# Attention values over four quadrants of TensorE, expert chunks laid out by routing counts, and expert weight halves made early

**Profile.** How to read it: one execution, slowest core, us unless ns; L and a number is a source line. 1 busy time by engine, 2 the same in 40 slices (tenths; PEclk the granted TensorE clock), 3 DMA queues, 4 the chain that set the end, 5 groups by cost and what they waited for, 6 DMA issues and landing times.

```text
span 5132.4 us, 140622 instructions
## 1 busy us (share of the span) xinstructions
PE 4601.3 (90%) x55208; PEld 4171.8 (81%) x55208; DVE 3398.0 (66%) x6200; ACT 2752.9 (54%) x6763; POOL 2055.5 (40%) x2131
## 2 busy tenths in 40 slices
PE   8999999999866659888888893899999999999997
PEld 7888888888765658778887883788898989898996
DVE  4656555656422237777787783787878787778786
ACT  5766666766522226566565562455454545455453
POOL 2222221222000015566666677344454545444455
PEclk9999999999888879888898896999999999999998
DMA  5555555555477676666665662101111111111000
GB/s 150 159 155 159 154 152 147 161 149 160 137 220 231 179 235 200 185 203 204 200 182 164 198 180 74 45 23 47 36 44 60 33 45 47 61 43 31 11 22 0
DMA packets 748718, 627.04 MB, mean 122 GB/s; under 512 B 380009, under 2 KB 719361, under 8 KB 743793
## 3 DMA queue, kind: packets, MB, share of 16 engines
q1 hardware_dynamic: 575728, 510.83, 33.6%
q0 software_dynamic: 40320, 74.98, 4.6%
q10 hardware_dynamic: 132096, 33.56, 3.4%
HBM read 334.49 MB, written 296.30 MB: 123 GB/s over the span
## 4 chain that ended last, share of the span: by engine, by line
PE 79%; issue 6%; DVE 6%; DMA 4%; POOL 3%; ACTq 1%; ACT 1%; SPq 0%; DVEq 0%; POOLq 0%
PE ps_s L768 17%; PE ps_t L783 16%; PE ps_p L645 9%; PE ps_t L609 9%; PE ps_s L584 5%; PE ps_p L652 4%; PE ps_t L596 4%; PE ps_p L617 3%; PE ps_p L707 3%; PE ps_p L677 3%; DMA v_in<-v_rows 3%; PE ps_s L677 2%; PE ps_t L677 1%; POOL slot_table L1340 1%; PE ps_p L747 1%
## 5 line engine op out<-in xcount | busy, mean ns | idle before, releaser
L783 PE MATMUL ps_t<-w_high,h_high 128*128 128x256 f32 x2560 | 728.0, 284 | 3.6 <-DVE h_low L1233 3.6
L783 PE MATMUL ps_t<-w_low,h_high 128*128 128x256 f32 x2560 | 712.0, 278 | 0.0
L783 PE MATMUL ps_t<-w_high,h_low 128*128 128x256 f32 x2560 | 711.8, 278 | 0.0
L930 ACT ACTIVATE h_raw<-ps_s,b 128x512 f32<-128x512 f32 x640 | 441.7, 690 | 442.1 <-PE ps_s L768 429.3
L1423 POOL DMA_INDIRECT xg<-x_rows,tok_g x336 | 381.0, 1134 | 688.7 <-issue 687.8
L1233 DVE TENSOR_TENSOR h_low<-h_raw,h_high 128x512 fp32r<-128x512 f32 x640 | 431.5, 687 | 320.5 <-ACT h_high L933 320.5
L804 ACT ACTIVATE c_ex<-c_sc,c_max 128x64 f32<-128x64 f32 x2048 | 502.3, 334 | 94.8 <-issue 77.3
L804 ACT ACTIVATE r_ex<-r_sc,r_max 128x64 f32<-128x64 f32 x2048 | 502.7, 334 | 37.0 <-DVE r_max L1005 34.3
L999 DVE TENSOR_TENSOR r_sc<-ps_s,masks 128x1024 f32<-128x1024 f32 x128 | 156.7, 1224 | 514.9 <-PE ps_s L584 514.9
L783 PEld LDWEIGHTS ps_t<-w_high,h_high 128*128 128x128 f32 x2560 | 481.7, 188 | 13.9 <-DVE h_low L1233 6.2
L783 PEld LDWEIGHTS ps_t<-w_low,h_high 128*128 128x128 f32 x2560 | 482.8, 189 | 3.4
(11 more groups left out here) (143 smaller groups left out, 10659.3 us busy)
## 6 DMA issues: line engine op xcount, KB each, us to landing
band<-in_bands SPq DMA_DIRECT2D x64, 768.0 KB, 4.2
v_rows<-v_st SPq DMA_DIRECT2D x256, 132.0 KB, 2.4
v_in<-v_rows SPq DMA_DIRECT2D x128, 264.0 KB
x_in<-in_x SPq DMA_DIRECT2D x128, 256.0 KB, 2.8
xb_rows<-xb_st SPq DMA_DIRECT2D x256, 128.0 KB, 2.7
q_cols<-r_q SPq DMA_DIRECT2D x128, 256.0 KB, 2.4
k_cols<-r_k SPq DMA_DIRECT2D x128, 256.0 KB, 2.3
lepe_rows<-big ACTq DMA_DIRECT2D x64, 512.0 KB, 8.4
```

The lines of the kernel that those rows point to most:

```text
L783: last = nc.tensor.matmul(ps_t[:, C * i:C * i + C], x_[:, f, rows], w2_hl[par][w_][:, f, :], start=(k == 0), stop=(k == 3 * FB - 1))
L930: nc.scalar.activation(h_raw[:, f, :], ps_s[:, f % 2, :], ACT.Relu, bias=b1_sb[par][:, f:f + 1]).then_inc(relu_done, 1)
```

**Old kernel.**

- time, median of 3 (lowest to highest): 5143.05 us (5132.69 to 5154.51)
- the profiled execution's own time: 5134.11 us
- its span: 5132.4 us
- mean granted TensorE clock: 0.936
- PE busy: 4601.3 us (90%)
- DVE busy: 3398.0 us (66%)
- ACT busy: 2752.9 us (54%)
- POOL busy: 2055.5 us (40%)
- moved by DMA: 627.04 MB in 748718 packets

**Computes.**

```python
q = x @ Wq.T + bq;  k = (x @ Wk.T + bk) * scaling;  v = x @ Wv.T + bv     # x: layer-normalised
lepe = depthwise_conv_5x5(v, Wlepe) + blepe
attn_w = softmax(einsum('bhqnd,bhknd->bhnqk', qr, kr) + mask_w)            # along a row
v1 = einsum('bhnqk,bhknd->bhqnd', attn_w, vr)
attn_h = softmax(einsum('bqwnd,bkwnd->bwnqk', qr, kr) + mask_h)            # along a column
out = (einsum('bwnqk,bkwnd->bqwnd', attn_h, v1) + lepe) @ Wo.T + bo
x = x + out
# experts: T = 32768 tokens, E = 8, C = ceil(1.25 * T / E) = 5120
probs = softmax(h @ gate_w + gate_b);  idx = argmax(probs)                 # h: layer-normalised
pos = position of the token among those of its expert;  kept = pos < C
hmid = relu(buf[e] @ w1[e] + b1[e]);  ybuf = hmid @ w2[e] + b2[e]          # 256 -> 1024 -> 256
x = x + nan_to_num(ybuf[idx, pos] * prob * kept)
```

**Patch.** Three things are changed together.

1. Values: a product's output now goes to partitions of its head parity `e` instead of its line `r`, so that the 64 products of a step go round four (rows, columns) quadrants of the array, and the two lines land in different PSUM banks. v, v1, the convolution result and the output projection follow the new layout: v1 is stored as half rows (132 numbers), the convolution result is read as half rows (128 numbers), and the division by the softmax sum is two instructions instead of one.
2. Chunks: `USED` = 64 + 7 = 71 chunks. VectorE works out from the routing counts, after the last image, which expert and which slots each chunk has; GpSimd fetches slots and weights by indirect DMA with these indices. A fetch of weights whose expert is the one that the buffer holds already gets indices out of bounds.
3. Weights: in every second step of the rows stage an eighth of an expert is loaded, split on VectorE and both halves are stored to DRAM, with the biases behind them. In the expert stage a fetch takes 128 rows of 4,104 numbers (w1) and 128 rows of 4,352 numbers (w2).

```diff
+    USED = TOK // CHUNK + E - 1
+    TABLE = USED + RING
...
-        ps_o = ps_t[:, :].rearrange("p (t n) -> p t n", t=TT)[:, :, 0:VROW].rearrange(
-            "p t (n d) -> p t n d", n=HEADS)
+        ps_o = ps_t[:, :].rearrange("p (r t n) -> p t r n", r=2, t=TT)[:, :, :, 0:PARITY * VCOLS].rearrange(
+            "p t r (n d) -> p t r n d", n=PARITY)
...
-                            for e in range(2):
-                                for r in range(2):
-                                    n = 4 * c + 2 * i + e
-                                    rows = slice(64 * r, 64 * r + 64)
+                            for r in range(2):
+                                for e in range(2):
+                                    rows, heads = slice(64 * r, 64 * r + 64), slice(64 * e, 64 * e + 64)
                                     last = nc.tensor.matmul(
-                                        ps_o[rows, t, n, :], exT[rows, 2 * (2 * i + c) + t, 64 * e:64 * e + 64],
-                                        v[rows, t, :, n], start=True, stop=True)
+                                        ps_o[heads, t, r, 2 * c + i, :], exT[rows, 2 * (2 * i + c) + t, heads],
+                                        v[rows, t, e, :, 2 * c + i], start=True, stop=True)
...
+            def load_weights(u):
+                e, k = u // 8, u % 4
+                if u % 8 < 4:
+                    part = w1[e].rearrange("(c p) n -> p c n", p=P)[:, k // 2, PART * (k % 2):PART * (k % 2) + PART]
+                    sp.dma_start(w_raw[:, :], part).then_inc(w_load, 16)
...
+            def store_weights(u):
+                e, k = u // 8, u % 4
+                to = (w1_t if u % 8 < 4 else w2_t)[P * e:P * e + P, :]
+                sp.dma_start(to[:, PART * k:PART * k + PART], w_high[:, :].bitcast(F32)).then_inc(w_stored, 16)
+                sp.dma_start(to[:, HALF + PART * k:HALF + PART * k + PART], w_low[:, :].bitcast(F32)
+                             ).then_inc(w_stored, 16)
...
+                if s.valid and s.s % 2 == 1:
+                    sp.wait_ge(w_split, s.turn + 1)
+                    store_weights(s.turn)
+                    if s.turn + 1 < LAST // 2:
+                        load_weights(s.turn + 1)
...
+                if s.valid and s.s % 2 == 0:
+                    need(dve, w_load, 16 * s.turn + 16)
+                    need(dve, w_stored, 32 * s.turn)
+                    settle(dve)
+                    link(nc.vector.tensor_copy(w_high[:, :], w_raw[:, :]))
+                    nc.vector.tensor_tensor(w_low[:, :], w_raw[:, :], w_high[:, :].bitcast(F32), ALU.subtract
+                                            ).then_inc(w_split, 1)
...
-                nc.vector.tensor_tensor(
-                    dst, ps_o[:, :, :, 0:KEY_DIM],
+                for r in range(2):
+                    last = nc.vector.tensor_tensor(
+                        dst[:, :, r], ps_o[:, :, r, :, 0:KEY_DIM],
+                        by_line[:, :, r].unsqueeze(3).broadcast_to([P, TT, PARITY, KEY_DIM]), ALU.mult)
...
+            link(v.tensor_scalar(t_count[:, :], r_run[:, :], float(CAP), None, ALU.min))
...
+            v.tensor_copy(weights_of[:, :], t_expert[:, :]).then_inc(tables_ready, 1)
...
-            scatter_tokens(0, RT)
-            slots_written(IMGS - 1)
+            scatter_tokens(0, RT // 4)
+            def take_weights(n):
+                for dst, src, landed in ((w1x, w1_t, w1_load), (w2x, w2_t, w2_load)):
+                    nc.gpsimd.indirect_dma_start(
+                        out=dst[n % 2][:, :].bitcast(F32), out_offset=None, in_=src,
+                        in_offset=bass.IndirectOffsetOnAxis(ap=weights_of[:, n:n + 1], axis=0),
+                        bounds_check=E * P - 1, oob_is_err=False).then_inc(landed[n % 2], 16)
...
+            pool.wait_ge(tables_ready, 2)
+            pool.wait_ge(w_stored, 32 * (LAST // 2))
+            pool.wait_ge(b_stored, 16 * (E + 1))
+            for n in range(2):
+                take_weights(n)
+            scatter_tokens(RT // 4, RT - RT // 4)
+            slots_written(IMGS - 1)
...
-            with pool.Fori(0, E * CHUNKS // RING) as h:
-                for ring in range(RING):
-                    n = h * RING + ring
-                    par = ring % 2
-                    inverse_deviations(n + 3, 1 - par)
-
-                    pool.wait_ge(yo_ready, done(n))
-                    settle(pool)
-                    gather(h + 1, ring)
+            for n in range(USED):
+                par = n % 2
+                pool.wait_ge(y_taken, done(n))
+                take_weights(n + 2)
+                pool.wait_ge(tok_taken, done(n))
+                take_slots(n + RING)
+                if n + 3 <= USED + 1:
+                    inverse_deviations(n + 3)
+
+                pool.wait_ge(yo_ready, done(n))
+                gather(n + RING)
```

More of the change, by code:

```diff
@@ L131, in metaformer_kernel @@
     PAIRS_A_SLICE = SLICE // 2
-    assert H == W == 64 and C == 256 and CAP % CHUNK == 0 and 2 * CHUNKS % RING == 0 and E % 2 == 0
+    HALF = KC * F
+    PART = HALF // 4
+    assert E * 8 == LAST // 2
+    assert H == W == 64 and C == 256 and CAP % CHUNK == 0 and HALF == FB * C and USED % 2 == 1
     assert IMGS == IMAGES and H == LINES * STEPS and C == SLICES * SLICE
@@ L182, in metaformer_kernel @@
         r_first = sb("r_first", [P, E])
+        t_n = sb("t_n", [P, TABLE])
+        t_part = sb("t_part", [P, 1])
+        t_fill = sb("t_fill", [P, CHUNKS])
+        t_count = sb("t_count", [P, E])
+        t_over = sb("t_over", [P, E, CHUNKS])
+        t_chunks = sb("t_chunks", [P, E])
+        t_base = sb("t_base", [P, E])
+        t_from = sb("t_from", [P, TABLE, E])
+        t_expert = sb("t_expert", [P, TABLE])
+        t_row = sb("t_row", [P, TABLE])
+        t_same = sb("t_same", [P, TABLE])
+        slots_of = sb("slots_of", [P, TABLE], I32)
+        weights_of = sb("weights_of", [P, TABLE], I32)
         with ExitStack() as attention:
@@ L239, in metaformer_kernel @@
             hn = sba("hn", [P, 2, TT, C])
-            oT_sb = sba("oT_sb", [P, KC, ST])
+            oT_sb = sba("oT_sb", [P, 2, ST])
             hT_sb = sba("hT_sb", [P, KC, ST])
             lg_st = sba("lg_st", [P, 2, TT, E])
[L244 to L248, removed]
+        w1x = [sb(f"w1x{n}", [P, 2 * HALF + FB], F32R) for n in range(2)]
+        w2x = [sb(f"w2x{n}", [P, 2 * HALF + C], F32R) for n in range(2)]
+        w1_hl = [[w1x[n][:, HALF * k:HALF * k + HALF].rearrange("p (c f) -> p c f", c=KC) for k in range(2)]
+                 for n in range(2)]
+        w2_hl = [[w2x[n][:, HALF * k:HALF * k + HALF].rearrange("p (f c) -> p f c", f=FB) for k in range(2)]
+                 for n in range(2)]
+        b1_sb = [w1x[n][:, 2 * HALF:2 * HALF + FB].bitcast(F32) for n in range(2)]
+        b2_sb = [w2x[n][:, 2 * HALF:2 * HALF + C].bitcast(F32) for n in range(2)]
         xg = [sb(f"xg{n}", [P, CT, C]) for n in range(RING)]
@@ L332, in settle, with looped_chunks @@
             eng.sem_inc(passed, 1)
[L334 to L340, removed]
-            settle(eng)
-            with eng.Fori(turn, turns_end) as h:
-                for ring in range(RING):
-                    emit(base + h, ring)
-            for c in range(turns_end * RING, end):
-                emit(base + c // RING, c % RING)
+        def looped_chunks(eng, unroll, emit):
+            settle(eng)
+            with eng.Fori(0, USED // unroll) as h:
+                for k in range(unroll):
+                    emit(h, k)
+            for k in range(USED % unroll):
+                emit(USED // unroll, k)
         def token_rows(dram, q):
@@ L460, in _ @@
             load_v1(Step(0, 0))
[L462 to L467, removed]
             def by_columns(s):
@@ L483, in by_columns @@
                     need(sp, lepe_added, q.index - 1)
-                    sp.dma_start(lepe_in[:, q.par], token_rows(lepe_t, q)).then_inc(lepe_load[q.par], 16)
+                    for e in range(2):
+                        sp.dma_start(lepe_in[64 * e:64 * e + 64, q.par],
+                                     lepe_t[bass.ds(q.index * ST, ST), P * e:P * e + P].rearrange(
+                                         "(l h) c -> h l c", h=H)).then_inc(lepe_load[q.par], 16)
                 if s.valid and s.s == 3:
@@ L516, in _ @@
             load_logits(IMGS - 1)
[L519 to L560, removed]
             for n in range(2):
                 sp.wait_ge(x2_stored[n], 64 * (LAST // 2))
-                sp.wait_ge(scattered[n], 16 * CT * (E * CHUNKS // 2))
+                sp.wait_ge(scattered[n], 16 * CT * ((USED + 1 - n) // 2))
         @block.tensor
@@ L691, in by_columns @@
                     need(pe, oT_done, q.index)
-                    four_transposes(ps_p[0], o2[:, q.par]).then_inc(oT_ready, 1)
+                    for line in range(LINES):
+                        last = nc.tensor.transpose(ps_p[0][:, P * line:P * line + P], o2[:, q.par, line, :], ident[:, :])
```

(109 more changed lines are left out.)

211 lines of the change are left out of this document (103 added, 108 removed).

**Forecast.** The prediction took TensorE to bound the kernel in two of the three places changed, the rows and the experts. Its sum was 5143 - 212 - 90 - 60 + 20 + 30, about 4830 us, range 4745 to 4930.

**After the run.** Run time went down by 4.5%.

The changed kernel takes 4912.73 us, the kernel before 5140.76 us (each a median of 4): ratio 0.9549, 95% interval 0.952 to 0.9578, 228 us less. The forecast was 4830 us, 4745 to 4930: inside, near the slow end. One of the changed kernel's four executions took 12633.43 us; there is no trace of it, and its cause is open. The ratio leaves it out and the median of 4912.73 counts it; the other three have a median of 4909.97 us.

A forecast was written before the change was run, and what follows sets the result against it.

The forecast's parts named there:

- The direction: Whole kernel: faster by over 0.5%, with a chance of 0.94.
- The nine chunks of TensorE work: Experts: nine of 80 chunks fall away, all on the path, at 23.5 us each: 212 us less.
- The waits in the expert stage: Experts: at seven changes of expert two weight fetches of 4.3 MB come, partly too late: 30 us of waits in all.
- still off the path: Experts: three more indirect DMAs a chunk bring GpSimd from 10.6 to 14 of 23.5 us, without setting the pace.
- Values in the rows: Rows stage: four quadrants take 90 to 130 us off; VectorE and DMA eat some, so 90 us less.
- 19 to 24 ns: Rows stage: time per value product on four quadrants, against 35 ns on two.
- Values in the columns: Columns: of the same 90 to 130 us only 60 us less, as TensorE is busy 84%.
- The stretch between the columns and the experts: Between last column and first chunk: small VectorE operations, eight indirect DMAs and queued weights add 20 us.
- The strongest way to a slower kernel: Experts: 17 KB rows cost GpSimd 8 us per fetch, chunks 30.6 us, kernel about 5300 us; chance of slower 0.04.

**Why the prediction was right or wrong.**

**The direction and the main cause were right.** The main cause of the 228 us is that the expert stage walks 71 chunks of tokens instead of 80. The nine chunks of TensorE work that fall away were priced at 9 x 23.5 = 212 us. With ten empty chunks added the changed kernel took 5141.9 instead of 4912.7 us, 22.9 us each, so nine are worth 206 us. The second cause is the values' new layout (the small attention products go round four quadrants of the array instead of two): alone it took the kernel from 5147.8 to 5045.4 us, 102 less. Together these two would be 308 us; some 80 of them did not arrive. The losses below are as much: 29, 35 and 9 us in the experts and 9 between the stages; 10 lost at the start of the rows stage and 13 won in the convolution nearly cancel.

**The waits in the expert stage: right that there are some, wrong in what and how much.** The forecast had 30 us, for weights that land too late at the changes of expert, and GpSimd "still off the path" with its 14 of 23.5 us a chunk. GpSimd's load came out as 14.6 us, but the weights were waited for only 2 us. Instead the fetch of 4 KB of slots stood 11.3 us behind 4.3 MB of weights in GpSimd's queue, twice at each of seven changes of expert, and late gathers passed this on to VectorE and TensorE: these 14 chunks took 59 us more than as many ordinary ones, where the kernel before had six long chunks with 24 us. With the two fetches in the other order the kernel took 4857.4 us, 55 less. GpSimd's mean load says nothing here; for two chunks at each change it was on the path.

**A longer chunk, a term that was missing.** The forecast kept the chunk of the kernel before. The ordinary chunk, one that is not at a change of expert, went from 23.10 to 23.51 us on average, 71 x 0.41 = 29 us. About half of it is the place of the new weight buffers in SBUF: with w2, the second layer's weights, moved by 64 bytes the second layer's products start 114 ns apart again and not 120 (medians), and the ordinary chunk takes 23.30 us. The kernel's time did not follow: that run was only 7 us faster (4905.5), within the noise, and beside the other order of the fetches the move gave nothing (4861.6 against 4857.4 us). There the next expert's weights were fetched 1.4 to 1.7 us later at four of the seven changes, because nine indirect DMAs ahead of them took GpSimd 10.7 to 10.9 us instead of 9.2; at the first of these TensorE stood 3.6 us and then ran 3.4 us at the lower clock (granted share 0.50). Why they took longer is open. The expert stage adds up: 9 x 23.10 = 208 us less, 29 more for the longer chunk, 35 more for the long chunks (59 against 24), and 9 more left for start and end: 135 us less, as measured.

**Values in the rows: mechanism right, size too large, reason wrong.** "19 to 24 ns" for a value product came out as 19.7 ns, 125 us less of TensorE's time. The forecast took 90 of them and blamed VectorE and the DMA engines for the rest; the stage gave 54 us: its steady part 62 less, the start of the program 10 more. The largest single brake was ScalarE: it copied the transposed input before it took q out of PSUM, and with values of 1.2 instead of 2.2 us TensorE reached the next q product before the bank was free, 45.8 us in all (3.0 in the kernel before). With ScalarE's order turned round alone the kernel took 4884.7 us, 28 less, and that wait was gone; the steady part then stood 93 us below that of the kernel before, so that some 30 of the 125 stay with smaller waits that no run took apart. The weights made in this stage did not slow it: without them, with the values changed alone, its steady part is 1254.4 us, with them 1251.1.

**Values in the columns: 60 forecast, 36 measured.** TensorE's busy time fell by 122 us, and 85 us came back as idle time. The waits for VectorE's division grew from 62.8 to 106.1 us and those for the values' input from 50.6 to 61.5 us. The new layout brings both: with the values changed alone they are 99.7 and 63.8 us, and the columns take 27 us less. The division itself did not get longer: its two instructions of 0.62 us a step overlap and keep VectorE busy for 138.3 us in all, the one of 1.10 us before for 140.6. TensorE reaches it earlier; what else holds VectorE up there no run took apart.

**The stretch between the columns and the experts: 20 forecast, 9 measured.** The convolution, for which nothing was forecast, took 13 us less (456.4 against 469.8). With the values changed alone it did not (471.9 us), so it comes from the rest of the change. Three long waits of TensorE at the first convolution products (`ps_s`), for which the trace names nothing, fell from 114.7 to 102.7 us in all, and that is most of it; why is open.

**The strongest way to a slower kernel did not come.** It priced a fetch of 17 KB rows of weights, or its skipping, at 8 us of GpSimd, which would have put GpSimd on the path of every chunk; the rows of GpSimd's work in the changed kernel have 1.1 and 1.5 us:

```profile
L1431 POOL DMA_INDIRECT w2x<-w_halves,weights_of x73 | 110.3, 1511 | 22.3 <-issue 22.3
...
L1431 POOL DMA_INDIRECT w1x<-w_halves,weights_of x73 | 81.9, 1121 | 172.5 <-DMA out<-yo,tok_s 156.4 <-DVE y_sb L1280 12.9 <-issue 3.3
```

**What to carry to other kernels.**

Issue the small transfer that others wait for ahead of the large one in the same queue: here that order alone was worth 55 us of 4913. A group of products that is made twice as fast gives back only what the next engine's order of work allows, so look at who frees the bank behind it; and an engine with 60% load on average can still be the path in the few steps in which everything falls due. When buffers are regrouped, compare the distance between the starts of equal products before and after: 64 bytes of place cost 6 ns of 120 here, 0.2 us of a chunk of 23.5. And look at what the rest does with such a gain: beside the other order of the fetches the same 0.2 us did not shorten the kernel. When steps are by turns of two lengths, compare averages and not medians.

**What the runs showed of the hardware.**

The place of operands in SBUF changed the pace of equal products by 5%: 120 ns apart with w2 and the hidden activations at the same place modulo 128 bytes, 114 when they stood 64 apart, as in the kernel before (medians). It is not the whole rule. In the run with w2 moved the first layer's products in every second chunk went from 229 to 233 ns apart on average, though their operands kept their places modulo 128. Over all chunks the average went from 231.2 to 234.0 ns. And some second layers ran at 118, there and in the kernel before. What decides it is open.

A quadrant product of 64 x 64 weights and 33 columns takes 240 ns from start to end whether two or four quadrants are in use; over four they take 19.7 ns each on average (34.9 over two), about as much as the scores with half as many rows (153.4 us for 8,192, 18.7 ns).

A fetch whose rows are all skipped is not free for GpSimd, nor clearly cheaper for it than one that moves 2.1 MB. 57 of the 73 fetches of w1 move nothing. In the changed kernel they take 1.04 us as a rule and the other 16 take 0.99 to 1.36 us; with the slots fetched first the 57 take 1.65 us as a rule and the 16 take 0.99 to 1.79 us.

In the run with the slots first and w2 moved TensorE's granted clock fell after a stop of 3.6 us: it was 1.00 during the stop, and soon after TensorE started again it was 0.50 for 3.4 us.
